# Two shift-and-attend stacks: half of a shifted copy moves from a transfer to POOL, and the mask product is split into four 64x64 quarters

## The edit

Two parts. The left half of xsh is written by a POOL copy (keep_same), in the step in which the statistics are taken, ahead of the rotary sum of tile s + 2; the transfer for it is gone, and VectorE waits for both. The mask is put into PSUM by four products instead of two: for each half of the output partitions (u) and each bank (r) one of 64 rows by 64 output partitions; rows 64r to 64r + 63 of the identity and the mask are used for bank r, and the table is changed so that both halves of its rows hold the same. With two kinds of 64-row masks, only u = 0 of a sequence's first tile takes the special one.

```diff
-                        first = 1 if n % TB else 0
-                        for r in range(2):
-                            te.matmul(PS[:, 4 + r, :], ident_b[:, :], over(mask[:, first, :], 1, [P, 8, 2 * LW]),
-                                      start=True, stop=False, skip_group_check=True)
+                        for u in range(2):
+                            kind = 0 if n % TB == 0 and u == 0 else 1
+                            for r in range(2):
+                                rows = slice(64 * r, 64 * r + 64)
+                                te.matmul(PS[64 * u:64 * u + 64, 4 + r, :], ident_b[rows, rows], over(mask[rows, kind, :], 1, [64, 8, 2 * LW]),
+                                          start=True, stop=False, skip_group_check=True)
...
-                        ve.wait_ge(shifted, 64 * (g // 2 + 1) + 48 * ((g + 1) // 2))
+                        ve.wait_ge(shifted, 48 * (g // 2 + 1) + 32 * ((g + 1) // 2))
+                        ve.wait_ge(same_out, g + 1)
...
+                    def keep_same(g):
+                        gp.wait_ge(y_add, 4 * g + 4)
+                        at_ge(gp, xnorm_out, g - 1)
+                        gp.tensor_copy(xsh[:, g % 2, :, 0:D // 2], group(Y, g % NG)[:, :, 0:D // 2]).then_inc(same_out)
+
...
+                        measured = phase(s, 5)
+                        if measured is not None:
+                            keep_same(measured)
                         if s + 2 < NL:
                             add(s + 2, 0)
                         if 0 <= s < NL:
                             normalise_weights(s)
                         if s + 2 < NL:
                             add(s + 2, 1)
-                        measured = phase(s, 5)
                         if measured is not None:
                             root(measured)
...
-                        sp.dma_start(xsh[:, par, :, 0:D // 2], Y[:, tiles, 0:D // 2]).then_inc(shifted, 16)
...
-    first = allowed & ((np.arange(P)[:, None] >= LW) | (k >= LW))
+    first = allowed & ((np.arange(P)[:, None] % (2 * LW) >= LW) | (k >= LW))
```

More of the change, by code:

```diff
@@ L1237, in build @@
         nT_out, gelu_out, XST_out = signals("l_nT_out l_gelu_out l_XST_out")
-        fvar_out, fmid_out, xnorm_out, h_out, f_add, froot_out = signals("l_fvar_out l_fmid_out l_xnorm_out l_h_out l_f_add l_froot_out")
+        same_out, fvar_out, fmid_out, xnorm_out, h_out, f_add, froot_out = signals("l_same_out l_fvar_out l_fmid_out l_xnorm_out l_h_out l_f_add l_froot_out")
         v_spread, ready, shifted = signals("l_v_spread l_ready l_shifted")
```

## The computation

```python
def shift_tokens(t):
    a, s = jnp.split(t, 2, -1)
    s = jnp.pad(s, ((0, 0), (1, 0), (0, 0)))[:, :-1]
    return jnp.concatenate([a, s], -1)
...
    mask = (it < jb) | (it > jb + w) | (jb == -1)
    sim = jnp.einsum('bhwie,bhwje->bhwij', bq, bk2) * QK_SCALE
    sim = jnp.where(mask, -jnp.finfo(sim.dtype).max, sim)
    attn = jax.nn.softmax(sim, -1)
...
def ffn_layer(x, g, bln, W1, b1, W2, b2):
    mu = x.mean(-1, keepdims=True)
    var = ((x - mu) ** 2).mean(-1, keepdims=True)
    xn = (x - mu) / jnp.sqrt(var + 1e-05) * g + bln
    hg = xn @ W1 + b1
    a, gate = jnp.split(hg, 2, -1)
    return a * jax.nn.gelu(gate, approximate=False) @ W2 + b2
for i in range(DEPTH):
    x = attn_layer(shift_tokens(x), Wqkv[i], q_scale[i], k_scale[i], Wo[i]) + x
    x = ffn_layer(shift_tokens(x), ln_g[i], ln_b[i], W1[i], b1[i], W2[i], b2[i]) + x
```

## Where the time went without the edit

| quantity | value |
|---|---|
| time, median of 3 (lowest to highest) | 4346.16 us (4344.17 to 4351.9) |
| the profiled execution: time, span | 4355.26 us, 4354.0 us |
| busy: TensorE, VectorE, ScalarE, POOL | 89%, 70%, 59%, 61% |
| mask products (L1311) | 384 of 128x512, bf16, median 379 ns each from start to end |
| score products (L1317), values (L1366) | 64x32 tiles of the array, 64 columns, f32 |
| left-half transfer into xsh (L1824) | 48 issues, median 657 ns on the SyncE queue each |
| TensorE's waits before the values (L1366) for V transfers | 82.1 us in 47 waits and 95.0 us in 53 |
| chain that ended last, by engine | PE 25%, SyncE queue 6%, POOL 2% |

### Its profile

How to read it: one execution, slowest core, us unless ns; L and a number is a source line. 1 busy time by engine, 2 the same in 40 slices (tenths; PEclk the granted TensorE clock), 3 DMA queues, 4 the chain that set the end, 5 groups by cost and what they waited for, 6 DMA issues and landing times. The chain is left out here.

```text
span 4354.0 us, 158762 instructions
## 1 busy us (share of the span) xinstructions
PE 3861.5 (89%) x66864; PEld 2706.7 (62%) x66864; DVE 3055.7 (70%) x6301; ACT 2565.4 (59%) x4921; POOL 2642.3 (61%) x2220
## 2 busy tenths in 40 slices
PE   7988792799999999999999536999999999999996
PEld 5655561466666766667666424666666676666764
DVE  4456576777777778777787357778777777877773
ACT  3335360466767666666676304666666666766764
POOL 2039092676676767667676206766666677767772
PEclk7569896899999999999999757999999999999998
DMA  3000000132333323333333101333333233333222
GB/s 97 1 1 1 1 1 0 43 95 65 93 80 77 88 72 87 82 82 82 77 86 84 38 0 41 87 76 86 78 84 80 74 88 84 78 80 80 67 71 55
DMA packets 303234, 276.83 MB, mean 64 GB/s; under 512 B 158136, under 2 KB 201664, under 8 KB 302528
## 3 DMA queue, kind: packets, MB, share of 16 engines
q1 hardware_dynamic: 302528, 266.68, 24.1%
HBM read 51.58 MB, written 1.05 MB: 12 GB/s over the span
## 5 line engine op out<-in xcount | busy, mean ns | idle before, releaser
L1350 PE MATMUL PS<-l_wqkv,XNT 128*128 128x512 f32 x768 | 392.1, 633 | 0.6 <-issue 0.4
L1344 PE MATMUL PS<-l_wqkv,XNT 128*128 128x512 f32 x768 | 381.1, 619 | 2.5 <-issue 1.5
L1337 PE MATMUL PS<-l_wqkv,XNT 128*128 128x512 f32 x768 | 368.8, 603 | 6.1 <-DVE l_UQ L1619 2.3
L1492 ACT ACTIVATE m_sq<-PS 128x512 f32<-128x512 f32 x384 | 225.9, 595 | 197.4 <-PE PS L1344 160.6
L1492 ACT ACTIVATE l_sq<-PS 128x512 f32<-128x512 f32 x384 | 226.0, 595 | 197.3 <-PE PS L1344 160.4
L1758 POOL TENSOR_TENSOR l_Pm<-l_Pm,l_rs 128x1024 f32<-128x1024 f32 x96 | 182.8, 1904 | 237.1 <-DVE l_rs L1629 237.1
L1758 POOL TENSOR_TENSOR m_Pm<-m_Pm,m_rs 128x1024 f32<-128x1024 f32 x96 | 182.8, 1904 | 233.2 <-DVE m_rs L1629 233.2
L1647 DVE TENSOR_TENSOR XN<-PS,XN 128x128 f32<-128x128 f32 x192 | 56.1, 292 | 281.4 <-PE PS L1396 281.4
L1616 DVE TENSOR_TENSOR l_QR<-PS,l_rot 128x512 f32<-128x512 f32 x192 | 131.7, 686 | 164.8 <-ACT l_sq L1492 158.5
L1616 DVE TENSOR_TENSOR m_QR<-PS,l_rot 128x512 f32<-128x512 f32 x192 | 131.7, 686 | 164.2 <-ACT m_sq L1492 158.0
L1753 POOL TENSOR_TENSOR m_QR<-m_QR,m_UQ 128x1024 f32<-128x1024 f32 x96 | 227.7, 2372 | 19.8 <-DVE m_UQ L1619 19.8
(11 more groups left out here) (363 smaller groups left out, 11342.7 us busy)
## 6 DMA issues: line engine op xcount, KB each, us to landing
l_V<-l_Vt SPq DMA_DIRECT2D x576, 128.0 KB
m_V<-m_Vt SPq DMA_DIRECT2D x576, 128.0 KB
l_V<-l_Vt SPq DMA_DIRECT2D x384, 64.0 KB
m_V<-m_Vt SPq DMA_DIRECT2D x384, 64.0 KB
l_wqkv<-l_wqkv_dram SPq DMA_DIRECT2D x144, 128.0 KB, 2.4
l_rot<-l_rot_dram SPq DMA_DIRECT2D x48, 256.0 KB, 3.9
l_wo<-l_wo_dram SPq DMA_DIRECT2D x24, 256.0 KB, 3.5
l_w<-l_w_dram SPq DMA_DIRECT2D x12, 341.0 KB
```

What stands on the lines that cost most here:

```text
L1337: te.matmul(PS[:, b, :], tile_T(n), weights(n, b * 512, (b + 1) * 512), start=True, stop=True).then_inc(q_pr)
L1344: te.matmul(PS[:, 2 + b, :], tile_T(n), weights(n, INNER + b * 512, INNER + (b + 1) * 512), start=True, stop=True).then_inc(k_pr)
L1350: m = te.matmul(PS[:, r, :], tile_T(n), wv, start=True, stop=True)
L1492: ac.activation(sq[:, c, b * 512:(b + 1) * 512], PS[:, 2 * c + b, :], ACT.Square).then_inc(sq_out)
```

## On the chip

New time over old: 0.9946, so faster.

| | before | after |
|---|---|---|
| time, median | 4344.51 us (4340.42 to 4351.9, 6 runs) | 4319.78 us (4317.42 to 4329.01, 6 runs) |
| ratio after to before, 95% interval | | 0.9946, 0.9933 to 0.9959 |
| the profiled execution, span | 4354.0 us | 4316.7 us |

The kernel is faster by 0.54%, some 24 us. The two profiled executions differ by 37 us, more than the medians; what follows reads places from the traces and sizes from the ratios.

A forecast was written before the change was run, and what follows sets the result against it. TensorE was taken to set the pace in the two stacks. The mask's 19 us, counted at 85%, gave about 16 us off 4346; copy and freed transfer, 6 us each, cancelled: 4330 us, range 4306 to 4354.

The forecast's parts named there:

- the freed transfer: SyncE queue: the dropped transfer frees 0.66 us each time ahead of value transfers TensorE waits for, giving 6 us back.
- these cancel: POOL copy against SyncE queue: 6 us added by the copy and 6 us given back by the removed transfer.
- what the mask costs TensorE: Mask products before the scores: four stream together, 0.10 us net less a step, 19 us over 192 steps.
- the change of tile shape: Between projection and mask on TensorE: 0.20 us for wide products before smaller tiles, set against 0.25 us saved a step.
- how much of it arrives: TensorE in the two stacks: 85% of time saved there reaches the end, about 16 of 19 us.
- The rival for slower: Mask and copy: tile change costs both sides, products run two by two, copies delay TensorE; about 4375 us; slower 0.15.

## Afterwards

### Why the prediction was right in sum and wrong in its parts

The forecast was 4330 us, 16 us faster, all of it by the mask, with the copy and the freed transfer cancelling. Measured were 4319.78 us, a ratio of 0.9946 (0.9933 to 0.9959), 24 us faster: the direction and the range held, the account of where it comes from did not. That the sum came as near as it did is partly luck: the mask was counted too high by some 7 us and the copy part too low by some 17.

**The main cause: the SyncE queue.** With the POOL copy in place of the left-half transfer, and the mask left as it was, the kernel was 17 us faster (ratio 0.9961, 0.9948 to 0.9974); with the mask part alone it was 9 us faster (0.998, 0.9967 to 0.9994). The transfer that went away stood in a serial queue, ahead of the ten transfers that spread the next tile's V, which TensorE needs for its value products. In the 48 steps behind a shift V's finished copy had waited 1.25 us on average for the queue to come to it, once 3.5 us; after the change it waited 0.58 us. TensorE's waits for V fell from 65.5 to 40 us. Two edits that moved the same bytes move the same wait. With the last row's small transfer split in three the queue was held 1.5 us longer at each of the 48 shifts, V waited 2.71 us for it, and the kernel was 54 us slower (ratio 1.0124). With the shift's 127-row transfer issued as 112 and 15 rows a stall of nearly 6 us went away, V waited 0.03 us, and the kernel was 35 us faster (0.9919), of which some 12 us come from a shift that lands earlier at the ends of the two stacks and not from V. Part of the copy part's gain may still be that of the bytes: with a transfer of only 64 numbers left in place of the whole one the kernel was 9 us faster (0.998, 0.9967 to 0.9993), though V waited for the queue as long as before.

**The step that was off: "these cancel".** The forecast gave the freed transfer 6 us and charged the copy 6 us. Without transfer and without copy the kernel was about 20 us faster (0.9953), and with the copy 17; so the relief was undersized by three times, and the copy costs some 4 us or less. The copy took 0.40 us for the forecast 0.5, and the waits of TensorE for POOL's multiply rose by 8 us in the trace, mostly not felt at the end. The relief was there to be read: the waits for V transfers were the largest of TensorE in the stacks, and of 100.7 us that TensorE took over its undisturbed pace around the value products 56.5 lay two steps behind a shift, in a quarter of the steps. The forecast priced the transfer by its own 0.66 us and did not ask what stands behind it in the queue and how late it already is. Between the first issue of a shift and the end of its last the queue was held 8.5 us before and 7.6 after; 0.9 us with 48 shifts is 43 us, of which some 17 to 20 arrived.

**Right: what the mask costs TensorE.** Forecast were 0.25 us less for the products, some 0.15 us given back by the change of tile shape, 0.10 us net, 19 us in 192 steps. The trace has 0.19 us less, 0.09 us given back, 0.10 net and some 18 us; the two parts were off by as much as each other. Four quarters share the array: with the mask issued twice over, the extra set of four cost 0.21 us a step, no more than one product of the full array.

**Wrong: how much of it arrives.** The forecast counted 85%, since TensorE was busy for 97% of the stretch. The mask part alone brought 9 us; the mask issued twice cost 19 us at the end for 41 us on TensorE; put on top of the shorter queue (127 rows issued as 112 and 15) the mask part brought 12.5 us, on top of the longer one (the last row's transfer in three) 6. Added work is partly absorbed where TensorE would have waited for V: with the mask issued twice these waits fell from 40.0 to 28.7 us. That saved work is given back as a longer wait is not shown: with the mask part they stood at 58.9 us after 65.5, at 113.5 after 115.7 with the longer queue and at 34.5 after 33.3 with the shorter one. Where the rest goes is not settled: in the trace with the mask part alone, the gaps among the small products for which the profile names no cause grew by 13 us, but over the other kernels such gaps vary between 23 and 38 us without following the mask.

**The rival for slower** assumed that the tile change costs 0.20 us on both sides, that the four products run two by two and that every copy delays TensorE by 0.5 us. None of it happened: the change in front of the mask cost 0.09 us, the four ran together, and the waits for POOL rose by 8 us in all. Its sum was also off: 48 copies at 0.5 us are 24 us and not 12, and 4346 + 19 + 12 is 4377.

### What to carry to other kernels

A transfer that goes away from a busy issuing queue is not priced by its bytes or its own issue alone, but first by what waits behind it: read how long the next transfer's data lay ready before it was issued, and whether an engine waits for it later. And a stretch in which an engine is 97% busy can still give back only a part of what is saved there: here 9 of some 20 us, and 12.5 of 17 with the queue's backlog gone. Small products that use quarters of the array are worth it even with a shape change around them. When an edit to a queue pays more than its waits explain, look at the ends of the pipeline too: 12 of 35 us lay there.

### What the runs showed of the hardware

An issue on the SyncE queue took 0.55 to 0.8 us in most cases (single ones up to 2.4 us), but the one behind a transfer of 127 rows (508 pieces of 256 B) took 6.5 us every time (6434 to 6582 ns in the first stack of the changed kernel), whatever it was itself: of three equal small transfers behind it the first took 6.56 us and the other two 0.59 and 1.42 us. With the 127 rows issued as 112 and 15 the next took 0.75 us. Behind a transfer of 128 rows, and behind those of 64 rows, no such stall was seen.

While the queue stalls, the transfer engines are nearly idle. Two stretches, of the kernel before within the stall and of the kernel with 112 and 15 rows at the same work (start and end, length; busy us and instructions of TensorE, its weight loads, VectorE, ScalarE and POOL; granted clock, share of the transfer engines, GB/s):

```profile
1442.50:1448.00 5.50, 5.50 (x153) 4.22 (x153) 5.47 (x12) 4.69 (x10) 2.78 (x3) 1.00 0.08 17
```

```profile
1442.50:1443.50 1.00, 1.00 (x42) 0.42 (x44) 1.00 (x3) 0.80 (x2) 1.00 (x3) 1.00 0.92 197
```

In the first the 16 engines are busy for 0.08 of the time, what one and a third of them would be, and move 17 GB/s; in the second for 0.92, with 197 GB/s (the transfer of 128 rows before it has a part in that).

The Trainium skill, in "DMA: Bandwidth & Descriptors", section "Why a DMA increments its semaphore by 16 and not by 1", says that the number of transfer engines used is the largest one up to 16 that divides the slowest dimension of both sides, and that 127 partitions go to a single engine. The trace agrees, with the 0.08, and the cure fits (112 rows divide by 16, 15 rows by 15). Why the queue's next issue is held while that engine works is not shown.

The change from wide products to 64x64 tiles of bf16 cost 0.09 us, that from wide products to 64x32 tiles of f32 0.20 us, both over what the same wide products take in front of a full-size mask and at the full granted clock.
